# Attention output kept with heads as rows and normalised by spread reciprocals, beside fp32 transposes to token rows and back

### What is the reference?

```python
score = Q @ swapaxes(K, -1, -2) / sqrt(dim)              # Q, K with rope
score = score - 1e10 * (1 - tril)
weights = softmax(score)
attn = weights @ V
merged = transpose(attn, (0, 2, 1, 3)).reshape(batch, seq, dim)
out = merged @ ow
...
h = silu(x @ w_gate[e]) * (x @ w_up[e])                   # each expert e
routed = sum_e combine[:, e] * (h @ w_down[e])            # top 8 of 16 by sigmoid scores
y = x_in + out + routed + shared
```

### Which lines change?

The attention output stays with heads on the partitions. The four groups are kept side by side in `oT` (128 x 4 x 512 fp32). For each half (two groups) the eight denominator rows go to a DRAM scratch, come back as a 128x32 tile, are inverted by DVE in one instruction, go to a second scratch and are broadcast over the 32 rows of their head in `recip`; the 16 value rows are copied over the 16 rows behind them (`twice_in`). DVE multiplies `oT` by `recip`, ACT writes `upper` (an fp16 tile with the upper 16 rows of each head's 32, zero in the lower ones), and POOL subtracts it from `oT` into the fp16 tile `mixed`: rounded values in the lower rows, what their rounding left in the upper ones. The output weights are loaded twice, once for each 16 rows, by eight small DMAs. `project` runs at unit 9 and not at unit 2; the first down matmul starts the accumulation. The DMAs of a half stand in SP's queue around the transposes of q and k. The fills of q, k, v and of the combine weights alternate between two PSUM banks.

```diff
-AUX_FREED_BY = {"qk0": "logits", "qk1": "qk0", "qk2": "qk1", "qk3": "qk2", "cT": "qk3", "v01": "cT", "v23": "v01"}
+AUX_BANK = {"logits": 0, "qk0": 1, "qk1": 0, "qk2": 1, "qk3": 0, "cT": 1, "v01": 0, "v23": 1}
+AUX_FREED_BY = {"qk1": "logits", "qk2": "qk0", "qk3": "qk1", "cT": "qk2", "v01": "qk3", "v23": "cT"}
+NORM_AT = {(2, 1): [0], (3, 0): [1], (5, 2): [2], (6, 2): [3]}
+UPPER_AT = {(3, 1): [0], (3, 2): [1], (6, 1): [2], (8, 1): [3]}
...
-                             (ow16[:, :, :], ow.rearrange("(k p) n -> p k n", p=P))):
+                             *((ow16[HD * k:HD * (k + 1), :, :],
+                                ow.rearrange("(g r i) n -> r i g n", g=NG, i=HD)[k // 2]) for k in range(2 * 4))):
...
+            def spread_denominators(b, half):
+
+                k = 2 * b + half + 1
+                groups = slice(2 * half, 2 * half + 2)
+                sp.wait_ge(oT_out, NG * b + 2 * half + 2)
+                sp.dma_start(ddram, oT[HD:P:HP, groups, :]).then_inc(den_out, 16)
+                sp.wait_ge(den_out, 16 * k)
+                sp.dma_start(den[:, :], ddram.rearrange("r g (c w) -> (r g c) w", w=HP)).then_inc(den_in, 16)
+                for r in range(4):
+                    sp.dma_start(oT[HP * r + HD:HP * (r + 1), groups, :],
+                                 oT[HP * r:HP * r + HD, groups, :]).then_inc(twice_in, 16)
+
+            def send_reciprocals(b, half):
+
+                k = 2 * b + half + 1
+                sp.wait_ge(rden_done, k)
+                sp.dma_start(rdram.rearrange("r g (c w) -> (r g c) w", w=HP), rden[:, :]).then_inc(recip_out, 16)
+                sp.wait_ge(recip_out, 16 * k)
+                if half == 1:
+                    sp.wait_ge(norm_done, NG * b + 2)
+                for r in range(4):
+                    sp.dma_start(recip[HP * r:HP * (r + 1), :, :], rdram[r].partition_broadcast(HP)).then_inc(recip_in, 16)
...
                 if not first:
+                    spread_denominators(n - 1, 0)
                     turn_qk(n)
+                    send_reciprocals(n - 1, 0)
+                    spread_denominators(n - 1, 1)
+                    send_reciprocals(n - 1, 1)
...
+            def mix(b, g):
+                pool.wait_ge(upper_done, NG * b + g + 1)
+                pool.tensor_tensor(mixed[:, g, :], oT[:, g, :], upper[:, :], ALU.subtract).then_inc(mix_done, 1)
...
+                    for g in {3: [0], 4: [1], 7: [2], 8: [3]}.get(e, ()):
+                        mix(b, g)
...
+            def take_upper(b, g):
+                act.wait_ge(norm_done, NG * b + g + 1)
                 if g >= 1:
-                    act.wait_ge(o_full, NG * b + g)
-                act.activation(oT[:, :], OUT[:, g % 2, :], ACT.Copy).then_inc(oT_out, 1)
+                    act.wait_ge(mix_done, NG * b + g)
+                act.activation(upper[:, :], oT[:, g, :], ACT.Copy, scale=upper_lanes[:, 0:1]).then_inc(upper_done, 1)
...
+            def invert(b, half):
+                dve.wait_ge(den_in, 16 * (2 * b + half + 1))
+                dve.reciprocal(rden[:, :], den[:, :]).then_inc(rden_done, 1)
+
             def normalise(b, g):
...
+                dve.wait_ge(recip_in, 16 * 4 * (2 * b + g // 2 + 1))
+                dve.wait_ge(twice_in, 16 * 4 * (2 * b + g // 2 + 1))
+                dve.tensor_tensor(oT[:, g, :], oT[:, g, :], recip[:, g % 2, :], ALU.mult).then_inc(norm_done, 1)
...
-                normalise(b, NG - 2)
+                invert(b, 0)
                 for e in range(UNITS):
                     for gap in range(3):
-                        if e == 1 and gap == 0:
-                            for k in range(KD):
-                                dve.wait_ge(m_hi, KD * b + k + 1)
-                                dve.scalar_tensor_tensor(out=mlo[:, k, :], in0=aux[:, k, :], scalar=HS, in1=mhi[:, k, :],
-                                                         op0=ALU.mult, op1=ALU.subtract).then_inc(mT_out, 1)
+                        if (e, gap) == (2, 0):
+                            invert(b, 1)
+                        for g in NORM_AT.get((e, gap), ()):
+                            normalise(b, g)
                         if gap == 1:
-                            if e == 0:
-                                normalise(b, NG - 1)
                             times_up(b, e)
...
-            def outputs_by_token(b, g):
-
-                pe.wait_ge(oT_out, NG * b + g + 1)
-                if g >= 1:
-                    pe.wait_ge(norm_done, NG * b + g)
-                for t in range(NT):
-                    last = nc.tensor.transpose(aux[:, 0, t * P:(t + 1) * P], oT[:, t * P:(t + 1) * P], id32[:, :])
-                last.then_inc(o_full, 1)
-
-            def merged_by_head(b, more):
...
                 for t in range(NT):
-                    for k in range(KD):
-                        for part in (mhi, mlo):
-                            mm(out_t[t], part[:, k, t * P:(t + 1) * P], ows[:, k, :],
-                               start=(t % 2 == 0 and k == 0 and part is mhi), stop=False, skip_group_check=True)
+                    for g in range(NG):
+                        mm(out_t[t], mixed[:, g, t * P:(t + 1) * P], ows[:, g, :], start=False, stop=False, skip_group_check=True)
...
-                        if e == 2 and gap == 0:
+                        if e == 9 and gap == 0:
                             project(b)
```

More of the change, by code:

```diff
@@ L96, in layer @@
 def layer(nc, x, qw, kw, vw, ow, gate_w, w_gate, w_up, w_down, sw_gate, sw_up, sw_down,
-          cos_t, sin_t, eye16, eye32, eyebig, above_t, below_t, out):
+          cos_t, sin_t, eye16, eye32, eyebig, above_t, below_t, upper_t, out):
     with ExitStack() as ctx:
@@ L129, in layer @@
         hlo = sb("hlo", [P, 4, S], F16)
[L130 to L136, removed]
+        oT = sb("oT", [P, NG, S], F32)
+        recip = sb("recip", [P, 2, S], F32)
+        osb = recip[:, :, :].rearrange("p k (t d) -> p (k t) d", d=D)
+        mixed = qk16
+        upper = sb("upper", [P, S], F16)
+        upper_lanes = sb("upper_lanes", [P, 1], F32)
+        den = sb("den", [P, HP], F32)
+        rden = sb("rden", [P, HP], F32)
+        ow16 = hlo[:, 0:2, :].rearrange("p a (b d) -> p (a b) d", d=D)
+        ows = sb("ows", [P, NG, D], F16)
         qkvw = sb("qkvw", [P, KD, 3 * D], F16)
@@ L146, in layer @@
         cT = sb("cT", [E, S], F32)
-        gw32, gwn, gjunk = (merged[:, t, :] for t in range(3))
+        gw32, gwn, gjunk = (oT[:, t, 0:D] for t in range(3))
         gwT = sb("gwT", [P, 2, KD, E], F16)
@@ L173, in layer @@
         wrec = sb("wrec", [P, NT], F32)
-        orec = sb("orec", [P, NT * 4], F32)
         psum = ctx.enter_context(nc.psum_tensor("psum", [P, 8, 512], F32))
         aux, ps, OUT = psum[:, 0:2, :], psum[:, 2:6, :], psum[:, 6:8, :]
+        ddram = nc.dram_tensor("den_scratch", [4, 2, S], F32, kind="Internal").ap()
+        rdram = nc.dram_tensor("recip_scratch", [4, 2, S], F32, kind="Internal").ap()
         cdram = nc.dram_tensor("c_scratch", [B, E, S], F32, kind="Internal").ap()
@@ L205, in layer @@
         s2_full, exp_done, masked = sem("s2_full"), sem("exp_done"), sem("masked")
-        pv_done, oT_out, o_full, orec_done, norm_done = (
-            sem(n) for n in ("pv_done", "oT_out", "o_full", "orec_done", "norm_done"))
-        mT_full, m_hi, mT_out = sem("mT_full"), sem("m_hi"), sem("mT_out")
+        pv_done, oT_out, norm_done, upper_done, mix_done = (
+            sem(n) for n in ("pv_done", "oT_out", "norm_done", "upper_done", "mix_done"))
+        den_out, den_in, twice_in, rden_done, recip_out, recip_in = (
+            sem(n) for n in ("den_out", "den_in", "twice_in", "rden_done", "recip_out", "recip_in"))
         g_full, u_full, silu_done, gu_done = (sem(n) for n in ("g_full", "u_full", "silu_done", "gu_done"))
@@ L240, in fill_bank @@
             first = isinstance(n, int) and n == 0
-            return psum[:, FIRST_BANK[name] if first else 1, :]
+            return psum[:, (FIRST_BANK if first else AUX_BANK)[name], :]
         def block_and_group(n, k):
@@ L253, in _ @@
             for dst, src in ((id16[:, :], eye16), (id32[:, :], eye32), (idbig[:, :], eyebig), (above[:, :], above_t), (below[:, :], below_t),
+                             (upper_lanes[:, :], upper_t),
                              (cos[:, :, :], cos_t.rearrange("(t p) d -> p t d", p=P)),
@@ L321, in body @@
                     send_c(b + 1, False)
+                else:
+                    for half in range(2):
+                        spread_denominators(b, half)
+                        send_reciprocals(b, half)
                 if ahead:
@@ L365, in _ @@
             pool.wait_ge(pool_set, 3)
-            pool.memset(vaug[:, :, :, HD:HD + 1], 1.0)
+            pool.memset(vaug[:, :, :, HD:HD + 1], 1.0 / HS)
             pool.memset(qkpad[:, :, :, :], 0.0).then_inc(pool_set, 1)
@@ L486, in take_oT @@
                 act.wait_ge(pv_done, NG * b + g + 1)
+                act.wait_ge(mix_done, NG * b)
```

(46 more changed lines are left out.)

### What did one profiled run look like?

How to read it: one execution, slowest core, us unless ns; L and a number is a source line. 1 busy time by engine, 2 the same in 40 slices (tenths; PEclk the granted TensorE clock), 3 DMA queues, 4 the chain that set the end, 5 groups by cost and what they waited for, 6 DMA issues and landing times.

```text
span 815.7 us, 15793 instructions
## 1 busy us (share of the span) xinstructions
PE 734.9 (90%) x5722; PEld 390.4 (48%) x5722; DVE 530.7 (65%) x942; ACT 432.0 (53%) x685; POOL 459.7 (56%) x434
## 2 busy tenths in 40 slices
PE   3462699999999999999999999999999999998997
PEld 1330145553556345553556345553556345552665
DVE  6791448877598648876598657877598656840321
ACT  3773473369333773369433773359433783358432
POOL 4266137764576436764576436764576437663675
PEclk9555599999999799999999799999999799999999
DMA  7603332331312321321312321321412321311000
GB/s 206 202 0 131 103 55 59 117 97 47 90 58 78 102 53 58 116 83 53 97 58 71 109 53 58 116 71 57 105 58 64 103 53 58 116 60 38 1 1 27
DMA packets 78343, 62.87 MB, mean 77 GB/s; under 512 B 55776, under 2 KB 72048, under 8 KB 74224
## 3 DMA queue, kind: packets, MB, share of 16 engines
q1 hardware_dynamic: 78320, 62.59, 26.7%
HBM read 45.27 MB, written 4.46 MB: 61 GB/s over the span
## 4 chain that ended last, share of the span: by engine, by line
PE 67%; DVE 13%; issue 7%; ACT 7%; DMA 3%; POOL 1%; SPq 1%; DVEq 0%; ACTq 0%; POOLq 0%
PE psum L953 16%; PE psum L945 12%; PE psum L937 12%; PE psum L904 8%; DVE qkpad L663 6%; PE psum L890 5%; ACT probs L482 5%; PE psum L861 3%; PE psum L916 2%; DMA qkT<-qkpad 2%; PE psum L826 2%; PE psum L858 2%; PE psum L963 2%; DVE psum L661 2%; DVE xn L591 1%
## 5 line engine op out<-in xcount | busy, mean ns | idle before, releaser
L393 POOL TENSOR_TENSOR act<-act,cbc 128x512 f32<-128x512 f32 x136 | 172.8, 1270 | 174.7 <-DVE act L692 174.7
L497 ACT ACTIVATE act<-psum 128x512 f32<-128x512 f32 x136 | 81.2, 597 | 277.2 <-PE psum L937 277.2
L663 DVE TENSOR_REDUCE qkpad<-psum 128x4 f16<-128x512 f32 (+3 forms) x128 | 190.3, 1494 | 20.4 <-PE psum L861 18.5
L482 ACT ACTIVATE probs<-psum 128x1024 f32<-128x1024 f32 (+3 forms) x256 | 169.4, 707 | 48.5 <-PE psum L890 45.8
L953 PE MATMUL psum<-wd,hhi 128*128 128x256 f16 x1088 | 186.6, 274 | 0.7 <-POOL hlo L397 0.7
L397 POOL TENSOR_TENSOR hlo<-act,hhi 128x512 f16<-128x512 f32 x136 | 157.3, 1157 | 10.5 <-ACT hhi L503 10.5
L384 POOL TENSOR_SCALAR_AFFINE_SELECT probs<-probs 128x512 f32<-128x512 f32 x128 | 86.9, 685 | 125.4 <-ACT probs L482 125.2
L692 DVE SCALAR_TENSOR_TENSOR act<-psum,act 128x512 f32<-128x512 f32 x136 | 93.9, 690 | 90.4 <-PE psum L945 87.9
L953 PE MATMUL psum<-wd,hlo 128*128 128x256 f16 x544 | 148.3, 273 | 0.0
L945 PE MATMUL psum<-xnT,wu 128*128 128x512 f16 x544 | 139.8, 379 | 0.0
L937 PE MATMUL psum<-xnT,wg 128*128 128x512 f16 x544 | 139.8, 379 | 0.0
(11 more groups left out here) (103 smaller groups left out, 649.7 us busy)
## 6 DMA issues: line engine op xcount, KB each, us to landing
cbc<-c_scratch SPq DMA_DIRECT2D x32, 1024.0 KB, 4.9
out_y<-mT SPq DMA_DIRECT2D x16, 256.0 KB, 2.3
xn<-in_L_attn_x SPq DMA_DIRECT2D x8, 256.0 KB, 3.2
cbc<-in_L_ffn_w_down SPq DMA_DIRECT2D x1, 2048.0 KB, 8.9
xres<-in_L_attn_x SPq DMA_DIRECT2D x8, 256.0 KB, 2.9
qkT<-qkpad SPq DMA_TRANSPOSE x56, 3.3
xnT_next<-xn SPq DMA_TRANSPOSE x28, 2.4
c_scratch<-cT SPq DMA_DIRECT2D x8, 32.0 KB, 1.6
```

Source lines behind the costliest of these rows:

```text
L393: pool.tensor_tensor(a, a, cbc[:, e, :], ALU.mult).then_inc(h_done, 1)
L482: act.activation(probs[:, g % 2, 2 * pr:2 * pr + 2, POFF[j]:POFF[j] + n], ps[:, 2 * pr:2 * pr + 2, 0:n], ACT.Exp, scale=1.0 / 16.0).then_i ...
L663: dve.tensor_reduce(qkpad[:, i, 4 * g:4 * g + 4, HD], max_banks(n, k)[:, :, 0:P * (i + 1)], AX_X, ALU.max).then_inc(max_done, 1)
```

### How fast was the old version?

| | before |
|---|---|
| three runs, us | 816.5, 806.22, 819.2 |
| median, us | 816.5 |
| profiled execution: own time / span, us | 817.83 / 815.7 |
| mean granted TensorE clock | 0.933 |
| PE busy | 734.9 us (90%) |
| DVE busy | 530.7 us (65%) |
| POOL busy | 459.7 us (56%) |
| ACT busy | 432.0 us (53%) |
| DMA, share of 16 engines' span on the queue of SP | 26.7% |
| chain that ended last | PE 67%, DVE 13%, issue 7%, ACT 7%, DMA 3% |

### Faster or slower?

New time over old: 1.140, so slower.

| | before | after |
|---|---|---|
| median, us | 813.88 (4 runs) | 925.43 (4 runs, 922.46 to 926.99) |
| profiled execution: own time / span, us | 817.83 / 815.7 | 926.53 / 923.8 |
| mean granted TensorE clock | 0.933 | 0.890 |
| PE busy | 734.9 us (90%) | 744.1 us (81%) |
| PE's share of the chain that ended last | 67% | 43% |

The ratio is 1.140, 95% interval 1.130 to 1.150: slower. Some executions of the kernel before are slower ones at a lower granted clock (the profiled one among them), so each ratio leaves out the runs over 1.5% above the fastest of their kernel, here that of 819.2 us, and differs a little from that of the medians. PE has fewer matmuls and is busy longer, in a span that is 108 us longer.

A forecast was written before the change was run, and what follows sets the result against it. PE was taken to set the pace, its matmuls back to back. Per entry 6.5 + 1.5 - 3.7 is +4.3 us; seven entries +30 us, the last about even, 3 us at the start: about 850 us, between 826 and 872.

The forecast's parts named there:

- The sum: Per entry, 6.5 us of PE wait plus 1.5 us for DVE minus 3.7 us of gain: +4.3 us.
- The first wait: At PE's second fill, behind DVE's second inversion and first row maximum at about T + 15: PE waits 6 to 7 us.
- The step that failed: After PE's wait at the second fill, only DVE's multiplications were added, 1 to 2 us: +4.3 us per entry.
- moves and costs the same: `project`, moved within the expert units, still costs PE 1.8 us per entry.
- about even: The last entry, having no fills, neither gains nor loses much; the other seven lose 30 us.
- DVE's multiplications: Four per entry, about 0.69 us each, put 1 to 2 us into a DVE stretch with little slack.
- The gain: Per entry on PE, 3.2 us of transposes gone plus some 0.5 us from two fill banks: at most 3.7 us.
- The start: At the kernel's start, seven more constant DMAs cost 3 us.

### Why was the prediction wrong?

It forecast 850 us, 826 to 872, slower. The change is slower, but 925.43 us against 813.88, over three times the forecast loss of 34 us. The sum had one long wait of PE in each entry; the kernel has two, a stretch at half clock behind each, and a wait of ACT between them that holds up the experts.

**Main cause.** The normalisation now goes through five parties in turn (SP's queue, DVE, ACT, POOL, PE), and each stands at its wait in program order ahead of work that the expert stage needs at once. With the same work, and only the order moved behind the data and one tile made four, the kernel took 816.78 us, 1.1% over the kernel before (interval 0.6 to 1.5%) instead of 14.0%: nearly all of the loss was waits and what follows from them, not work. One on top of the other: the projection at unit 12 instead of 9 gave 32 us (893.44), the inversion, multiplications and subtractions later (and the projection at unit 13) gave 44 more (849.27), and four tiles for the upper halves 32 more.

**The first wait: right.** The forecast had DVE stand at the second inversion until about T + 15 and PE wait 6 to 7 us (T is where SP begins its transposes of q and k). In the trace the row-maximum piece behind it starts at T + 14.4 and PE idles 6.44 us before it. The landings were read from like DMAs and came out close: 2.1 us for the write of the reciprocals, 2.3 for that of the denominators, 1.7 for the read.

**The step that failed: what follows that wait.** The forecast ended its sum at T + 15, added 1.5 us for DVE and came to 4.3 us of loss in an entry. In the trace an entry is 2.4 us behind when the wait ends, 4.8 us at the first down matmul, 8.1 us at the row-maximum piece of unit 8 and 14.8 us at that of unit 9. Three terms were absent.

- The clock. Behind 6.4 us without a matmul the granted clock is 0.50, the 1.2 GHz level, and PE's next 5.7 us run at it almost to their end: four gate matmuls 1.89 us instead of 1.03. With matmuls put into the two waits the clock stayed at 1.00 behind both and the kernel took 899.38 us, 26 us less. By the Trainium skill, TensorE: Matmul & The Clock Gate, section "HAM oscillation — how this bites in real kernels", a PE that is left without work in each round of a loop starts each round cold; the trace agrees: the clock is 0.50 in the 3 us behind this wait, which comes in seven rounds of the loop over entries, and back at 1.00 from 561 us on.
- The single tile. ACT may not write the second upper half before POOL has subtracted the first. It stood 5.11 us there with the silu of unit 4 behind it; the silu came 2.1 us after the end of the matmuls that it reads, and DVE stood 4.30 us, the last 1.9 of them for that silu alone. Such waits of ACT are 60.0 us in the whole run. What they cost was tried in the later order only, where four tiles gave 32 us; in the order of the change it was not. The diff shows this wait (`mix_done` ahead of the copy) and the prediction didn't follow it.
- The last subtraction. POOL ends it at 587.2 us and the projection, fixed at unit 9, starts at 587.26, after 4.15 us of wait. Soon after its start the clock is at 0.50 again: its 16 matmuls take 3.01 us, and 1.92 with PE kept at work. The prediction said that the projection "moves and costs the same"; in that place it didn't. This wait stands in all eight entries (31.4 us), so the last entry was not "about even" either.

**DVE's multiplications: under-sized.** Forecast 0.69 us each by a pass of the same shape that has one input in PSUM; measured 1.18 us in the mean of 32, from 0.63 to 1.64. A pass of 0.68 us (at 554.72 us) has an idle POOL beside it; two of 1.63 and 1.22 us (at 571.28 and 575.95) began when POOL was in a pass of 1.16 and 1.15 us, and end 0.54 and 0.55 us after it, as if they had waited for its end. The Trainium skill, SBUF — State Buffer, section "Who interferes with whom", says that a DVE instruction with two inputs in SBUF and a GpSimd one that reads SBUF exclude each other; the rows agree. Cut to a sixteenth of the columns the pass still took 595 ns. With these multiplications and POOL's subtractions both so cut, in the kernel with the later order and four tiles, 20 us were gained (816.78 to 796.77); how much of that is DVE's and how much POOL's was not separated.

**The gain: over-sized for what was tested.** The forecast credited 3.2 us of transposes in each entry in full. Half of them, three of the four in each group, left out of the kernel before gave 802.86 us, ratio 0.9967 with an interval from 0.992 to 1.001, where their PE time is 14 us; in the traces an entry takes 89.6 us without them and 90.2 with them, 5 us in eight. About 4 of the 14 us turned into waits of PE for ACT's exponentials; where the rest of the difference lies was not found. Yet a gain of the change exists: with the waits gone and the added passes cut, 796.77 us stand beside 808.26, at a ratio of 0.985, so some 12 us (6 to 19 by the interval) is what this form gives with those passes nearly free. What of these 12 comes from the transposes in the expert stage, from DVE's and ACT's removed passes or from the second fill bank was not tried.

**The start.** Forecast 3 us for seven more constant DMAs; there are eight, one more for the tile that selects the upper rows. The first values matmul starts at 76.26 us instead of 74.93, 1.3 us later, and SP's first transposes of q and k behind the fills start at 115.95 us instead of 110.29, 5.7 us later; how much of that is the load and how much the new DMAs ahead of them was not separated.

### What carries over to other kernels?

When work leaves a busy engine for a longer chain through others, list each in-order wait of the new chain with what stands behind it in that engine's program; the chain costs what those stands make late, even where it adds little busy time. Then place each consumer behind the arrival of its data and give each handover its own buffer: here that alone turned +14% into +1%, with the same work. And add the slower clock behind every long gap of PE to the price of the gap.

### What did the runs show of the hardware?

- The price of a gap of PE does not end with the gap: after 6.44 us without a matmul the work behind it ran at 0.50, four gate matmuls in 1.89 us instead of 1.03, and after the 4.15 us ahead of the projection the clock fell to 0.50 once the projection had begun (3.01 us for 1.92). With PE kept at work through both gaps the clock stayed at 1.00.
- A DVE pass with both inputs in SBUF cost 0.63 to 1.64 us for the same shape, by what POOL was doing; 128x32 took half as long as 128x512.
- Four DMA transposes of 128 rows hold SP's queue for 5.4 us; a write of 4 rows to DRAM issued behind four broadcasts was ready to be read back after 2.3 us, beside 1.9 us for the one ahead of them.
